# A depth-64 second score product on alternating halves of the TensorE array, in a Perceiver layer on Trainium2

## The chip, the core and the metric

The kernel runs on one core of a Trainium2 chip. The metric is the device time of one execution in microseconds (us), lower is better. The core's engines run beside each other, each through its own queue in order, and meet through semaphores: TensorE (PE in the profile; its weight loads are shown apart as PEld), VectorE (DVE), ScalarE (ACT), GpSimd (POOL) and SyncE (SP), which issues most of the DMAs. TensorE multiplies a stationary operand (the weights, up to 128 rows of depth by 128 columns) with a moving one of up to 512 columns and writes to PSUM, which has eight banks of 512 float32 columns.

## What is computed

The reference is one layer of a Perceiver: cross-attention of 128 tokens to a context of 2048 rows for each of 8 batches, a self-attention whose weights are normalised 20 times over rows and columns, and a mixture of 8 experts. The change lies in the cross-attention:

```python
B, T, S, D, H, DK = 8, 128, 2048, 512, 16, 64
q = einsum('btd,dhk->bthk', layernorm(x), Wq) + bq
k = einsum('bsd,dhk->bshk', ctx, Wk) + bk
v = einsum('bsd,dhk->bshk', ctx, Wv) + bv
scores = einsum('bshk,bthk->bhts', k, q / sqrt(DK))
probs = softmax(scores, axis=-1)
x = x + einsum('bthk,hkd->btd', einsum('bhts,bshk->bthk', probs, v), Wo) + bo
```

## The kernel before

Four functions run one after another: `prepare` (queries, split weights), `cross_attention` (from about 82 to 2455 us), `self_attention` and `experts`. Products are made in float32r, TensorE's fast form of float32, which keeps fewer bits. So each operand is split into a high part (the value rounded to float32r) and a low part (the rest), and a full product is hi x hi + lo x hi + hi x lo.

In `cross_attention`, SyncE brings in context tiles, weights and queries; TensorE turns the context (L200) and makes keys and values of one group of four heads, the "fills" (L210 for values, L218 for keys), while the scores (L246), the transposes of the probabilities (L257) and their product with the values (L270) of the group before are made in between. All of it is one queue on TensorE, whose order is written out in `batch`: for each of the 128 heads (8 batches of 16) four rounds j, each with a transpose, a weighing and a fill, and in the second round the scores of the next head. In the last group of the last batch there are no fills. Two banks of PSUM (`pJ`) take the fills in turn, four (`pS`) hold one head's scores, 128 tokens by 2048 keys.

What leaves the fills: ScalarE writes a fill's high part to SBUF (L340 for values, L345 for keys, with the key bias added), and VectorE subtracts that from the fill and writes the low part (L422, L429). `keys` has for each of the four heads of a group 2048 columns; its rows 0 to 63 hold the high part of the key's 64 numbers, rows 64 to 127 the low part. A key fill holds 512 columns of two heads, one in the rows 0 to 63 of PSUM and one in rows 64 to 127.

`q` holds a head's queries twice, in rows 0 to 63 and again in rows 64 to 127, the high part at `q[:, i, 0, :]`, the low part at `q[:, i, 1, :]`. `score` makes, for each chunk c of 512 keys, a product with the high queries and a product with the low ones, both of depth 128 and into the same bank. The first gives q_hi x k_hi + q_hi x k_lo, the second q_lo x k_hi + q_lo x k_lo. After the eighth product the semaphore `scored` goes up, on which VectorE's row maximum (L437) waits, and then ScalarE's exponentials (L354).

The key bias is brought in once, at the start of the stage, by one DMA that stands ahead of the context tiles on SyncE's queue (L167), turned so that each of 64 rows holds 16 numbers.

One place elsewhere matters for the argument. In `self_attention`, L949 makes bursts of twelve products of depth 128 with 512 columns, and between them L974 makes the scores of four heads of depth 64, all four heads either in rows 0 to 63 or all in rows 64 to 127 (`h = 2 * k + n % 2`). They are plain float32, for which TensorE runs two instructions a product, so that a burst shows eight. And in `experts`, L1711 and L1712 transpose tokens in turn, 128 rows and 33 rows deep.

## Time and profile before

| | us |
|---|---|
| median of 3 runs | 3434.3 |
| lowest, highest | 3432.9, 3434.4 |
| span of the profiled execution | 3434.5 |
| TensorE busy (matmul) | 3120.0, 91% |
| VectorE busy | 1999.4, 58% |
| ScalarE busy | 1595.7, 46% |

The span is the time from the first to the last instruction of one profiled execution; it lies within 0.2 us of the median of the timed runs, so it can be set against them directly. A matmul's record lasts from its start to the end of its last result, so records of successive products overlap, and what a product costs in a row of them is read from start to start. "Idle before" an instruction is the engine's idle time ahead of it, with what ended it; "issue" there means that the profile shows nothing it waited for.

### The profile page before, as it was taken

The page shows a single profiled execution, that of the slowest core. Times are in us where ns is not written, and L with a number is a line of the kernel's source. Part 1 is how long each engine was busy: PE and PEld are TensorE (multiplying, and loading weights), DVE is VectorE, ACT ScalarE, POOL GpSimd, SP SyncE. Part 2 cuts the span into 40 slices and gives each one's busy share as a digit, 9 for nine tenths or more (in the row PEclk, how much of TensorE's full clock was granted, in tenths as well). Part 3 has the DMA queues.
Part 4 walks back from the last instruction along what each step waited for, and adds up shares of the span by engine and source line. Part 5 has one row for each costly group of instructions (what it writes and reads, how often), then busy time and mean ns, then how long its engine had stood idle before and what let it go on. Part 6 is the DMA issues. An engine that isn't in the chain of part 4 may idle for free. (4 is left out here: it accounts for less than half of the span.)

```text
span 3434.5 us, 68244 instructions
## 1 busy us (share of the span) xinstructions
PE 3120.0 (91%) x25686; PEld 2788.1 (81%) x25686; DVE 1999.4 (58%) x3501; ACT 1595.7 (46%) x3187; POOL 191.5 (6%) x102
## 2 busy tenths in 40 slices
PE   6899999999999999999999999999689499868886
PEld 5799888889888988888898888899547399858886
DVE  5455655555565555556555555655424788657774
ACT  3355555555555554555455455555412600045563
POOL 0000000000000000000000000000040400122222
PEclk9899999999999999999999999999899555768897
DMA  7311211121121121112112211211260000066663
GB/s 300 112 37 49 71 55 43 60 61 46 45 74 48 43 74 48 49 43 76 52 37 71 62 43 44 71 37 37 53 144 1 16 1 0 1 212 211 210 209 108
DMA packets 233795, 253.60 MB, mean 74 GB/s; under 512 B 21256, under 2 KB 168872, under 8 KB 233024
## 3 DMA queue, kind: packets, MB, share of 16 engines
q1 hardware_dynamic: 231968, 241.79, 22.6%
q0 software_dynamic: 1280, 4.20, 0.4%
q8 instruction: 159, 2.61, 0.3%
q10 hardware_dynamic: 288, 4.19, 0.3%
q14 instruction: 100, 0.82, 0.1%
HBM read 215.42 MB, written 34.70 MB: 73 GB/s over the span
## 5 line engine op out<-in xcount | busy, mean ns | idle before, releaser
L210 PE MATMUL fills<-wv_group,ctxT_hi 128*128 128x256 f32 x4096 | 804.3, 290 | 1.1 <-DVE ctxT_lo L414 0.6
L218 PE MATMUL fills<-ctxT_hi,wk_pairs 128*128 128x512 f32 x2048 | 694.2, 400 | 1.1 <-DVE keys L429 0.7
L210 PEld LDWEIGHTS fills<-wv_group,ctxT_hi 128*128 128x128 f32 x4096 | 663.9, 194 | 10.2 <-DVE ctxT_lo L414 7.1
L429 DVE SCALAR_TENSOR_TENSOR keys<-fills,bk,keys 64x512 fp32r<-64x512 f32 x512 | 383.5, 749 | 414.5 <-ACT keys L345 410.8
L210 PE MATMUL fills<-wv_group,ctxT_lo 128*128 128x256 f32 x2048 | 584.1, 285 | 0.0
L345 ACT ACTIVATE keys<-fills,bk 64x512 fp32r<-64x512 f32 x512 | 350.5, 684 | 418.2 <-PE fills L218 414.9
L218 PEld LDWEIGHTS fills<-ctxT_hi,wk_pairs 128*128 128x128 f32 x2048 | 386.5, 189 | 80.6 <-DVE ctxT_lo L414 2.1
L422 DVE TENSOR_TENSOR values<-fills,values 128x512 fp32r<-128x512 f32 x256 | 177.1, 692 | 446.0 <-ACT values L340 446.0
L466 DVE TENSOR_TENSOR probsT<-probsT_ps,probsT 128x512 fp32r<-128x512 f32 x504 | 348.6, 692 | 104.0 <-ACT probsT L377 94.2
L218 PE MATMUL fills<-ctxT_lo,wk_pairs 128*128 128x512 f32 x1024 | 401.0, 392 | 0.0
L210 PEld LDWEIGHTS fills<-wv_group,ctxT_lo 128*128 128x128 f32 x2048 | 397.6, 194 | 1.9
L340 ACT CAST values<-fills 128x512 fp32r<-128x512 f32 x256 | 150.1, 586 | 506.0 <-PE fills L210 506.0
L270 PE MATMUL o_ps<-probsT,values 128*128 128x256 f32 x2048 | 345.9, 291 | 24.5 <-DVE probsT L466 17.6
L377 ACT CAST probsT<-probsT_ps 128x512 fp32r<-128x512 f32 x504 | 296.0, 587 | 135.4 <-PE probsT_ps L257 129.7
L270 PEld LDWEIGHTS o_ps<-probsT,values 128*128 128x128 f32 x2048 | 287.2, 191 | 81.0 <-DVE probsT L466 46.0
L354 ACT ACTIVATE probs<-scores,neg_max 128x512 f32<-128x512 f32 x512 | 349.1, 692 | 3.6 <-DVE neg_max L437 3.5
L257 PE MATMUL probsT_ps<-ident,probs 128*128 128x128 f32 x2016 | 307.9, 275 | 40.6 <-issue 36.7
L437 DVE TENSOR_REDUCE neg_max<-scores 128x1 f32<-128x2048 f32 x128 | 292.5, 2285 | 31.5 <-PE scores L246 31.4
L246 PE MATMUL scores<-keys,q 128*128 128x512 f32 x1024 | 270.8, 407 | 0.0
L257 PEld LDWEIGHTS probsT_ps<-ident,probs 128*128 128x128 f32 x2016 | 234.7, 141 | 44.1 <-issue 39.4
L218 PEld LDWEIGHTS fills<-ctxT_lo,wk_pairs 128*128 128x128 f32 x1024 | 194.0, 189 | 34.9
L246 PEld LDWEIGHTS scores<-keys,q 128*128 128x128 f32 x1024 | 185.4, 191 | 34.1
(231 smaller groups left out, 3825.5 us busy)
## 6 DMA issues: line engine op xcount, KB each, us to landing
e_raw<-in_L_ffn_W SPq DMA_DIRECT2D x64, 1024.0 KB, 5.2
ctx_stage<-in_ctx SPq DMA_DIRECT2D x128, 256.0 KB, 2.8
wv_group<-wv_split SPq DMA_DIRECT2D x64, 512.0 KB
wk_pairs<-wk_split SPq DMA_DIRECT2D x128, 256.0 KB, 3.2
q<-q_split SPq DMA_DIRECT2D x256, 64.0 KB, 2.6
q_split<-p_qb SPq DMA_DIRECT2D x16, 512.0 KB, 3.7
o_parts<-o_half SPq DMA_DIRECT2D x128, 64.0 KB, 1.6
a_ua<-o_parts SPq DMA_DIRECT2D x32, 256.0 KB, 7.7
```

The source lines that it names most:

```text
L210: last = nc.tensor.matmul(pJ[:, bank[0], 256 * k:256 * k + 256], c[:, t, s:s + P], wv[:, w, t, :], start=t + n == 0, stop=t == DT - 1 and ...
L218: last = nc.tensor.matmul(pJ[:, bank[0], :], wk[:, p, w, t, :], c[:, t, 512 * j:512 * j + 512], start=t + n == 0, stop=t == DT - 1 and n == 2)
L246: last = nc.tensor.matmul(pS[:, 512 * c:512 * c + 512], q[:, i, n, :], keys[:, i, 512 * c:512 * c + 512], start=n == 0, stop=n == 1)
L257: last = nc.tensor.transpose(turned_bank(alone, j)[:, k, :], probs[:, P * (4 * j + k):P * (4 * j + k) + P], ident[:, :])
L270: last = nc.tensor.matmul(pO[:, 0:2 * P], values[:, g % 2, s, i, :], probsT[:, j % 2, k, :, :].rearrange("p n t -> p (n t)"), start=s == 0 ...
L345: last = nc.scalar.activation(keys[0:DK, x, 512 * j:512 * j + 512], pJ[DK * a:DK * a + DK, bk_, :], ACT.Identity, bias=bk_sb[:, 4 * g + x: ...
L354: nc.scalar.activation(probs[:, 512 * c:512 * c + 512], pS[:, 512 * c:512 * c + 512], ACT.Exp, bias=neg_max[:, h % 2:h % 2 + 1], accum_out ...
L377: nc.scalar.copy(probsT[:, j % 2, :, 0, :], turned_bank(not more, j)).then_inc(pt_hi, 1)
L422: nc.vector.tensor_tensor(values[:, g % 2, n:n + 2, :, DK:2 * DK], pJ[:, bk_, :].rearrange("p (s h k) -> p s h k", s=2, h=4), values[:, g ...
L429: last = nc.vector.scalar_tensor_tensor(out=keys[DK:P, x, 512 * j:512 * j + 512], in0=pJ[DK * a:DK * a + DK, bk_, :], scalar=bk_sb[:, 4 * ...
L437: nc.vector.tensor_reduce(neg_max[:, h % 2:h % 2 + 1], pS[:, :], AX.X, ALU.max, negate=True).then_inc(maxed, 1)
L466: nc.vector.tensor_tensor(probsT[:, j % 2, :, 1, :], turned_bank(not more, j), probsT[:, j % 2, :, 0, :].bitcast(F32), ALU.subtract).then_ ...
```

## The change

The first product of each chunk, with the high queries, stays as it is, but all four of them are issued first. The second product, with the low queries, has depth 64: it takes only the rows in which the high part of the keys lies, so that q_lo x k_lo is no longer added. For this the high part lies in rows 0 to 63 for the chunks 0 and 2 and in rows 64 to 127 for the chunks 1 and 3, with the low part in the other half. ScalarE and VectorE write it so, and the bias has to be there in both halves, for which a second DMA brings it to rows 64 to 127. The four products of depth 64 so lie in turn in the lower and the upper half of the array's rows, each into its own bank.

```diff
@@ cross_attention @@
-        bk_sb = sb("bk", [DK, XH], F32)
+        bk_sb = sb("bk", [P, XH], F32)
...
+        def hi_rows(j):
+            return slice(DK * (j % 2), DK * (j % 2) + DK)
+
+        def lo_rows(j):
+            return hi_rows(j + 1)
...
-                sp.dma_start(bk_sb[:, :], bk.rearrange("h k -> k h")).then_inc(bias_in, 16)
+                for u in range(2):
+                    sp.dma_start(bk_sb[DK * u:DK * u + DK, :], bk.rearrange("h k -> k h")).then_inc(bias_in, 16)
@@ score @@
                 for c in range(NCH):
-                    for n in range(2):
-                        last = nc.tensor.matmul(pS[:, 512 * c:512 * c + 512], q[:, i, n, :],
-                                                keys[:, i, 512 * c:512 * c + 512], start=n == 0, stop=n == 1)
+                    nc.tensor.matmul(pS[:, 512 * c:512 * c + 512], q[:, i, 0, :],
+                                     keys[:, i, 512 * c:512 * c + 512], start=True, stop=False)
+                for c in range(NCH):
+                    r = hi_rows(c)
+                    last = nc.tensor.matmul(pS[:, 512 * c:512 * c + 512], q[r, i, 1, :],
+                                            keys[r, i, 512 * c:512 * c + 512], start=False, stop=True)
                 last.then_inc(scored, 1)
@@ fill_hi_vk @@
-                    last = nc.scalar.activation(keys[0:DK, x, 512 * j:512 * j + 512], pJ[DK * a:DK * a + DK, bk_, :],
-                                                ACT.Identity, bias=bk_sb[:, 4 * g + x:4 * g + x + 1])
+                    last = nc.scalar.activation(keys[hi_rows(j), x, 512 * j:512 * j + 512], pJ[DK * a:DK * a + DK, bk_, :],
+                                                ACT.Identity, bias=bk_sb[hi_rows(j), 4 * g + x:4 * g + x + 1])
@@ fill_lo_vk @@
-                        out=keys[DK:P, x, 512 * j:512 * j + 512], in0=pJ[DK * a:DK * a + DK, bk_, :],
-                        scalar=bk_sb[:, 4 * g + x:4 * g + x + 1],
-                        in1=keys[0:DK, x, 512 * j:512 * j + 512].bitcast(F32), op0=ALU.add, op1=ALU.subtract)
+                        out=keys[lo_rows(j), x, 512 * j:512 * j + 512], in0=pJ[DK * a:DK * a + DK, bk_, :],
+                        scalar=bk_sb[hi_rows(j), 4 * g + x:4 * g + x + 1],
+                        in1=keys[hi_rows(j), x, 512 * j:512 * j + 512].bitcast(F32), op0=ALU.add, op1=ALU.subtract)
```

ScalarE and VectorE wait for 32 in place of 16 on `bias_in`.

TensorE's queue around the scores of a head before, as the built program has it. `probsT_ps` are the transposes, `fills` the products behind them:

```order
L257 MATMUL probsT_ps<-ident,probs 128x128 x4
L243 REGISTER_ALU
L246 MATMUL scores<-keys,q 128x512 x8
L229 REGISTER_ALU
L210 MATMUL fills<-wv_group,ctxT_hi 128x256
L210 MATMUL fills<-wv_group,ctxT_lo 128x256
```

And now (line numbers of the changed kernel):

```order
L267 MATMUL probsT_ps<-ident,probs 128x128 x4
L250 REGISTER_ALU
L252 MATMUL scores<-keys,q 128x512 x4
L256 MATMUL scores<-keys,q 128x512 x4
L236 REGISTER_ALU
L217 MATMUL fills<-wv_group,ctxT_hi 128x256
L217 MATMUL fills<-wv_group,ctxT_lo 128x256
```

The eight products stand in the same place; they have become four of L252 and four of L256, with the neighbours unchanged.

SyncE's queue at the start of the stage before:

```order
L127 UNCONDITIONAL_BRANCH
L167 DMA bk<-in_L_xattn_bk 64x16x1
L125 DMA ctx_stage<-in_ctx 128x512 x6
L117 DMA wv_group<-wv_split 128x4x256 x2
L125 DMA ctx_stage<-in_ctx 128x512 x10
```

And now:

```order
L133 UNCONDITIONAL_BRANCH
L174 DMA bk<-in_L_xattn_bk 64x16x1 x2
L131 DMA ctx_stage<-in_ctx 128x512 x6
L123 DMA wv_group<-wv_split 128x4x256 x2
L131 DMA ctx_stage<-in_ctx 128x512 x10
```

There is one more bias load, ahead of all context tiles.

## Rows read from the trace of the kernel before

**Rows 1.** The page: span, and each engine's busy time, share and instructions.

```profile
span 3434.5 us, 68244 instructions
...
PE 3120.0 (91%) x25686; PEld 2788.1 (81%) x25686; DVE 1999.4 (58%) x3501; ACT 1595.7 (46%) x3187; POOL 191.5 (6%) x102
```

**Rows 2.** Windows: the stretch, each engine's busy time, granted clock, DMA share, GB/s.

```profile
core 0: us, PE busy (x) PEld busy (x) DVE busy (x) ACT busy (x) POOL busy (x), PEclk, DMA share, GB/s
151.00:2430.00 2279.00, 2196.86 (x14366) 1971.28 (x14364) 1295.44 (x1855) 1211.98 (x2482) 0.00 (x0) 0.99 0.18 53
```

**Rows 3.** Groups of TensorE, 151 to 2430 us: busy, mean ns | idle before, releaser.

```profile
L210 PE MATMUL fills<-wv_group,ctxT_hi 128*128 128x256 f32 x3968 | 779.7, 290 | 0.5
L218 PE MATMUL fills<-ctxT_hi,wk_pairs 128*128 128x512 f32 x2001 | 679.0, 400 | 0.5
...
L270 PE MATMUL o_ps<-probsT,values 128*128 128x256 f32 x1980 | 331.3, 290 | 16.4 <-DVE probsT L466 9.8 <-issue 0.6
L257 PE MATMUL probsT_ps<-ident,probs 128*128 128x128 f32 x1984 | 301.7, 274 | 37.6 <-issue 36.7 <-ACT probs L354 0.8
L246 PE MATMUL scores<-keys,q 128*128 128x512 f32 x1000 | 262.5, 405 | 0.0
L200 PE MATMUL fills<-ident,ctx_stage 128*128 128x128 f32 x448 | 69.5, 277 | 24.8 <-DVE keys L429 23.4
```

**Rows 4.** Timeline of one head's scores: start, us, engine, line, form, count.

```profile
1500.75 2.09 PE L246 MATMUL scores<-keys,q 128*128 128x512 f32 x8
...
1501.06 0.19 PEld L246 LDWEIGHTS scores<-keys,q 128*128 128x128 f32 x1
...
1501.06 0.63 PE L246 MATMUL scores<-keys,q 128*128 128x512 f32 x2
1501.29 0.19 PEld L246 LDWEIGHTS scores<-keys,q 128*128 128x128 f32 x1
...
1502.67 0.28 PE L210 MATMUL fills<-wv_group,ctxT_hi 128*128 128x256 f32 x1
1502.68 0.19 PEld L210 LDWEIGHTS fills<-wv_group,ctxT_lo 128*128 128x128 f32 x1
1502.79 0.28 PE L210 MATMUL fills<-wv_group,ctxT_lo 128*128 128x256 f32 x1
```

**Rows 5.** Timeline around one burst of L974, products and weight loads.

```profile
2610.24 0.39 PE L949 MATMUL b_pw<-b_xT,s_wp 128*128 128x512 f32 x1
2610.56 0.96 PEld L974 LDWEIGHTS b_pL<-s_k,s_q 64*128 64x128 f32 x8 [0.36 <-issue]
2610.56 1.04 PE L974 MATMUL b_pL<-s_k,s_q 64*128 64x128 f32 x7
...
2611.44 0.27 PE L974 MATMUL b_pL<-s_k,s_q 64*128 64x128 f32 x1
...
2611.64 0.53 PEld L949 LDWEIGHTS b_pw<-b_xT,s_wp 128*128 128x128 f32 x3
...
2611.98 0.40 PE L949 MATMUL b_pw<-b_xT,s_wp 128*128 128x512 f32 x1
```

**Rows 6.** Timeline, the bursts of L949 and L974 in turn.

```profile
2614.65 1.16 PE L974 MATMUL b_pL<-s_k,s_q 64*128 64x128 f32 x8
2615.73 3.08 PE L949 MATMUL b_pw<-b_xT,s_wp 128*128 128x512 f32 x12
2618.75 1.16 PE L974 MATMUL b_pL<-s_k,s_q 64*128 64x128 f32 x8
```

**Rows 7.** Instructions that write or read the bias: ns min/median/max, first and last start.

```profile
L345 ACT ACTIVATE keys<-fills,bk x512: 679/685/689, 136.5 to 2428.3; 64x512 fp32r<-64x512 f32 x171
L429 DVE SCALAR_TENSOR_TENSOR keys<-fills,bk,keys x512: 743/750/756, 137.9 to 2429.8; 64x512 fp32r<-64x512 f32 x171
```

**Rows 8.** The stage's start: the timeline, then windows of one microsecond.

```profile
81.53 0.73 SPq L167 DMA_DIRECT2D bk<-in_L_xattn_bk  x1
82.32 2.07 SPq L125 DMA_DIRECT2D ctx_stage<-in_ctx  x4
...
85.28 1.12 PE L316 MATMUL fills<-ident,ctx_stage 128*128 128x128 f32 x4 [8.79 <-DMA ctx_stage<-in_ctx]
...
83.00:84.00 1.00, 0.00 (x0) 0.00 (x0) 0.00 (x0) 0.00 (x0) 0.00 (x0) 0.50 0.90 57
84.00:85.00 1.00, 0.00 (x0) 0.00 (x0) 0.00 (x0) 0.00 (x0) 0.00 (x0) 0.50 0.78 258
```

**Rows 9.** Timeline of the experts' row transposes, 128 and 33 rows in turn.

```profile
3120.54 0.33 PE L1711 MATMUL f_ph<-ident,f_eb 128*128 128x128 f32 x1
...
3120.80 0.25 PE L1712 MATMUL f_ph<-ident,f_eb 33*128 33x33 f32 x1
...
3120.98 0.33 PE L1711 MATMUL f_ph<-ident,f_eb 128*128 128x128 f32 x1
```

More of the change, by code:

```diff
@@ L396, in _ @@
             act.sem_inc(o_copied, 1)
-            act.wait_ge(bias_in, 16)
+            act.wait_ge(bias_in, 32)
             for u in range(ST):
@@ L485, in _ @@
             dve.sem_inc(scale_out, 16)
-            dve.wait_ge(bias_in, 16)
+            dve.wait_ge(bias_in, 32)
             for u in range(ST):
```

## The prediction

> **What bounds the kernel now.** I read the page first, for the engines' shares of the span [rows 1]. TensorE is busy 91% of it, VectorE 58%, ScalarE 46%; but a share over the whole span mixes stages, so the table of windows comes next [rows 2]. Cross-attention, where the change lies, runs from about 82 to 2455 us. From 151 to 2430 us TensorE is busy 2197 of 2279 us, the granted clock stands at 0.99 of full speed (the 2.4 GHz level), VectorE has 43% of the time free and the DMA engines are used to 18%. TensorE sets the time there. The groups by line for the same stretch say how strictly: the score products (L246) have no idle time before them at all, the fill products (L210, L218) 1 us in 9000 products, and what idle time there is (some 80 us) stands before the transposes and the weighing (L257, L200, L270), which the change leaves as they are [rows 3]. So each nanosecond put into or taken out of the scores' stretch of TensorE's queue moves everything behind it, and I count it in full. The chain that ended last covers only the final 19 us and says nothing about this stage, so I don't use it.
>
> One head's scores can be read off the timeline [rows 4]. Eight 512-column products start at 1500.75, the first still waiting for its weights; the second starts at 1501.06 and the first fill product behind them at 1502.67. That is (1502.67 - 1501.06) / 7 = 0.230 us a product. Each product has its own weight load, and it starts with the product before (loads at 1501.06 and 1501.29, products at the same times), so it is hidden.
>
> **Part 1: the four full products.** They keep all 128 rows. Now they come first and go to four banks in turn, with equal weights, still loaded each time (the changed program has as many instructions). Before, the step to another bank cost no more than the one to the same bank: 0.230 is the mean over both. Cost: nothing.
>
> **Part 2: the four half products.** Depth 64 shortens nothing by itself: a product's duration follows its columns, which stay 512. The gain must come from two products on different halves of the rows running together. Four steps of 0.230 are what there is to win, 0.92 us a head at most before prices.
>
> The price is changing between the whole array and half of it. The trace of before has no 512-column half product, but it has half products of the same depth: the self-attention scores (L974), bursts of eight 64-row instructions between twelve 128-row 512-column ones (L949) [rows 5]. There, the last full product starts at 2610.24, and the next weight load starts only at 2610.56 (0.32 later) instead of together with it; "issue" is named as the cause of the 0.36 us before it, so no data was missing. The load then stands open: the last of the eight products starts at 2611.44 and their step is 0.11, so the first was really under way at 2611.44 - 7 x 0.11 = 2610.67, 0.42 after the last full one in place of 0.23. **Going in: 0.19 lost.** On the way back the last half product starts at 2611.44, the second full one at 2611.98, so the first was under way at 2611.98 - 0.23 = 2611.75: 0.31 after it in place of 0.11. **Coming out: 0.20 lost.** The pattern as a whole agrees: from burst to burst 4.10 us [rows 6]. The step of L949 is (3.08 - 0.40 - 0.10) / 11 = 0.234, its last record and the open load taken off, that of L974 likewise (1.16 - 0.27 - 0.10) / 7 = 0.113; 12 and 8 of them make 3.71, so 0.39 a round trip. Both ways the load starts some 0.07 before the record of the product ahead ends, so it waits for the array to empty; a 512-column product's record is 0.12 longer than those of L974 (0.39 against 0.27), which makes the way out 0.31 + 0.12 = 0.43 after the last product begins. I take 0.42 for both ways, with 0.02 a head for their error.
>
> Then the sum for one head, from the start of the fourth full product to the start of the first fill product behind:
> before: 5 x 0.23 = 1.15 us.
> after: 0.42 (in) + three steps between the half products + 0.42 (out).
> The three steps are what no row shows. Bound above: 0.23 each, one product after another as now, 0.69. Bound below: the two of a pair together, the pairs 0.23 apart, 0.23 in all. I take the middle case: the second of a pair starts as soon as its weights are in, 0.11 after the first (the step of L974, and the 0.11 to 0.12 of the 256-column fill products [rows 4], is the nearest row for how fast one load follows another), while products of one half stay 0.23 apart. The starts are then 0, 0.11, 0.23, 0.34. Why this side: within L974's bursts each load starts under the running product ahead [rows 5], so loads aren't what would hold the second half product back; and its rows, its weights and its bank are not those of the running one.
> 0.42 + 0.34 + 0.42 = 1.18, against 1.15: **+0.03 us a head, 128 heads: +3.8 us.** The pairing wins 0.35 us and the two changes cost 0.38.
>
> The Trainium skill, "TensorEngine Tiling (Array Packing)", section Key Properties, holds that changing the tiling mode drains the engine, which the 0.39 above shows, and that separate tiles load and multiply in parallel, which no row here shows; it promises up to twofold speed for depth 64. By the doubling alone, without drains, the change would win 2 x 0.23 x 128 = 59 us.
>
> **Part 3: the keys' layout.** ScalarE (L345) and VectorE (L429) write the same 64 x 512 pieces, in odd chunks to the exchanged halves. Already now either reads one half of PSUM and writes another (half the heads lie in rows 64 to 127 of the fills), at 685 and 750 ns in the median [rows 7] with records that lie within 13 ns of each other. Cost: nothing, and both engines wait far more than they work there.
>
> **Part 4: the second bias load.** On SP's queue a second DMA like L167 stands ahead of the first context tiles. The issue takes 0.73 us, and the next starts 0.79 after the first [rows 8]; TensorE waits 8.79 us for those tiles, so this comes in full. Its 1024 pieces of 4 bytes kept the DMA engines 90% busy for one microsecond, against 78% in the next one at over four times the bytes. Between 0.8 and 1.8 us, once: I take 1.3.
>
> Sum: 3434.5 (the span; the median of the runs is 3434.3, so there is nothing to speak of around it) + 3.8 + 1.3 = 3439.6; **3439.5 us**, +0.15%.
>
> **The rivals.**
> *One after another.* Products on different halves don't overlap; the steps are 0.23. 0.42 + 0.69 + 0.42 = 1.53, +0.38 a head: +49 +1.3, **3485 us**, slower. For it: every 512-column product in this trace takes its 0.23, whatever ran before it. Against: all of them use the same rows as the one ahead. It decides as soon as the step after the first half product exceeds 0.11 by much.
> *Pairs in step.* Loads for the two halves also run side by side. 0.42 + 0.23 + 0.42 = 1.07, -0.08 a head: -10 + 1.3, **3426 us**, faster. The Trainium skill, "TensorE: Matmul & The Clock Gate", Part 3, section The mechanism, draws it so, with starts 4 ns apart. Against: within the bursts of the scores, of L949 and of L974 no load starts less than 0.11 after the one before it [rows 4, 5].
> *Cheap changes.* In the experts' row transposes a 128-row instruction alternates with a 33-row one (L1711, L1712) [rows 9]; a round trip takes 0.44 where two transposes in a row without a change take 0.22 (0.11 each, as every load-paced step here), so a change costs 0.11, not 0.19. With that, 0.16 less a head than forecast: -20.5, **3419 us**, faster. Against: these products are short, ours are the size of L949.
> *A half's load waits for that half's product.* Then the third half product starts 0.42 after the first and the last 0.53 after it: 0.42 + 0.53 + 0.42 = 1.37, +0.22 a head, +28 + 1.3, **3464 us**. The same page, section What overlaps and what doesn't, says that a load overlaps with running products only when the row group differs. The trace speaks against it: the loads at 1501.06 and 1501.29 start with a product on the same 128 rows, and in L974's bursts with one on the same 64.
> *Every change of half empties the array* like a change of mode. Three steps of 0.42: 2.10 in all, +0.95 a head, +122, **3557 us**. L974's bursts never change halves (the heads of one burst are all even or all odd), so nothing here excludes it.
> *Half products that are slower in themselves*, since L974's are another form: somewhere above 3485.
>
> **How the numbers follow.** Forecast 0.36; one after another 0.25; pairs in step 0.15; cheap changes 0.09; every change empties 0.07; load waits 0.05; slower in itself 0.03. About 0.2% (6.9 us) is what a measurement of this kernel can tell from no change. Of the forecast's 0.36, 0.03 lies over that line, since 0.02 us a head more is enough. Faster: 0.15 + 0.09 = 0.24. Same: 0.33. Slower: 0.03 + 0.25 + 0.07 + 0.05 + 0.03 = 0.43. The signs are mixed, so the likeliest case's own range stands beside it: 3436 to 3443, 0.02 us a head either way and the bias between its bounds. The whole range goes from the cheap changes to one after another, 3418 to 3486; outside are the two last, 0.10.
>
> **What the profile after would show.** In the timeline, the first half product's load starts 0.32 after the last full product, and the first fill's load as long after the last half product: if together, the change costs nothing. The starts of the four half products decide between the cases: 0.11, 0.12, 0.11 apart (forecast), 0.23 each (one after another), near 0, 0.23, 0 (pairs), 0.42 each (emptied every time). From a head's second product to the first fill it is 1.61 now; it should be two steps of 0.23 and then 1.18, 1.64. The group of L345 and L429 should keep 685 and 750 ns, and the first transposes should start about 1.3 us later than 85.28. What would make me wrong: a clock below 0.99 in the stretch, or new idle time before L210 or L218.

## The result, and the profile after

| | runs | median us | lowest, highest |
|---|---|---|---|
| before | 9 | 3432.9 | 3428.2, 3434.8 |
| changed | 9 | 3424.6 | 3417.7, 3430.2 |

The ratio is 0.9977, with a 95% interval of 0.9967 to 0.9987: 4 to 11 us faster, where 5 us slower was forecast. On another chip the same two kernels came to 3429.6 and 3427.1, ratio 0.9990 (0.9980 to 1.0001). Over both it is a gain of about 5 us. The second interval just includes no change at all; that the gain is real rests on the timelines of the heads below, more than on the medians.

The page of the changed kernel, to be set against [rows 1]; the groups of TensorE from 151 to 2430 us against [rows 3] (busy, mean ns | idle before):

```profile
span 3428.5 us, 68245 instructions
...
PE 3111.2 (91%) x25686; PEld 2718.6 (79%) x25686; DVE 1998.6 (58%) x3501; ACT 1604.3 (47%) x3187; POOL 191.4 (6%) x102
```

```profile
L217 PE MATMUL fills<-wv_group,ctxT_hi 128*128 128x256 f32 x3968 | 783.8, 290 | 0.5
L225 PE MATMUL fills<-ctxT_hi,wk_pairs 128*128 128x512 f32 x2009 | 689.6, 404 | 0.5
...
L252 PE MATMUL scores<-keys,q 128*128 128x512 f32 x504 | 148.5, 416 | 0.0
L256 PE MATMUL scores<-keys,q 64*128 64x512 f32 x502 | 92.5, 446 | 0.0
L207 PE MATMUL fills<-ident,ctx_stage 128*128 128x128 f32 x448 | 70.3, 279 | 24.7 <-DVE keys L439 23.4
```

The score products were busy for 262.5 us in [rows 3] and are for 241.0 now (148.5 + 92.5), while the fills behind them have more: 689.6 in place of 679.0 for one of the key groups (with 8 more in the window), since the first of each burst has the wait for its weights in its record. So busy time doesn't show the gain; the timeline does. One head's scores, products and loads, as in [rows 4]:

```profile
1482.50 0.76 PEld L252 LDWEIGHTS scores<-keys,q 128*128 128x128 f32 x4
1482.53 1.17 PE L252 MATMUL scores<-keys,q 128*128 128x512 f32 x4
...
1483.63 0.30 PEld L256 LDWEIGHTS scores<-keys,q 64*128 64x128 f32 x4 [0.36 <-issue]
1483.63 0.73 PE L256 MATMUL scores<-keys,q 64*128 64x512 f32 x4
1484.29 0.19 PEld L217 LDWEIGHTS fills<-wv_group,ctxT_hi 128*128 128x128 f32 x1 [0.37 <-issue]
1484.29 0.38 PE L217 MATMUL fills<-wv_group,ctxT_hi 128*128 128x256 f32 x1
...
1484.51 0.28 PE L217 MATMUL fills<-wv_group,ctxT_lo 128*128 128x256 f32 x1
```

Narrower windows of the same place take the groups apart:

```profile
1483.31 0.39 PE L252 MATMUL scores<-keys,q 128*128 128x512 f32 x1
...
1483.63 0.18 PEld L256 LDWEIGHTS scores<-keys,q 64*128 64x128 f32 x2 [0.36 <-issue]
...
1483.73 0.19 PEld L256 LDWEIGHTS scores<-keys,q 64*128 64x128 f32 x2
...
1483.96 0.40 PE L256 MATMUL scores<-keys,q 64*128 64x512 f32 x2
```

The fourth full product starts at 1483.31. The first load of the short ones starts 0.32 later, and with it, 3 ns apart in the trace, the second: two loads lie in 0.18 us, the length of one. The loads of the second pair come together at 1483.73, as the first pair gets under way. The products of the second pair start together at 1483.96, 0.33 after the records of the first (0.23 after they were under way), and the first fill's load comes 0.33 behind them. The second fill product is at 1484.51, so the first was under way at 1484.39. From the fourth full product to there it is 1.08 us, where it was 1.15.

Everywhere in the 128 heads the load before the short products stands open for the same cause:

```profile
L256 PEld LDWEIGHTS scores<-keys,q x512: 182/186/331, 155.0 to 2448.4; 64*128 64x128 f32 x171
...
  issue: 46.9, 128
```

That is 46.9 / 128 = 0.37 us of an idle load path a head, against 0.36 at L974 [rows 5].

**Where the 6.0 us between the two profiled spans lie.** Read from the starts of the scores of heads 1, 125 and 128: the first came at 154.00 in place of 151.21 (+2.8, the stage's start); over the 124 heads between, 6.8 were gained; the last three took 1.0 less; and what follows the last scores took 1.0 less, which the change doesn't touch. +2.8 - 6.8 - 1.0 - 1.0 = -6.0. Of the 6.8 about 1.6 are no gain of the change: in the first batch of before the clock fell once more, at 177 us, and one head took 18.57 us for it where the changed kernel's took 16.95. Nor are the 1.0 of the last three heads: they took 37.1 us before and 36.1 changed, with the clock at the 1.2 GHz level for 6.8 and for 3.4 us of them, and 35.7 in the run with only the order changed (e1 below), whose products are all full. The gain a head is not even. Starts of the scores of five heads in a row, the same ones in both kernels, and the time between them:

| head of the batch | 2 | 3 | 4 | 5 | 6 |
|---|---|---|---|---|---|
| before, start | 1346.68 | 1363.68 | 1380.56 | 1397.89 | 1415.21 |
| changed, start | 1345.71 | 1362.68 | 1379.52 | 1396.85 | 1414.15 |
| before, to the next | 17.00 | 16.88 | 17.33 | 17.32 | |
| changed, to the next | 16.97 | 16.84 | 17.33 | 17.30 | |

Behind the scores of heads 2 and 3 stands a value fill, behind those of 4 and 5 a key fill. The first keep 0.03 to 0.05 us, the others nearly nothing. Part of where it goes can be seen. Before the change a key fill ran on in the rhythm of the scores; its products of before:

```profile
1519.55 0.39 PE L218 MATMUL fills<-ctxT_hi,wk_pairs 128*128 128x512 f32 x1
...
1522.05 0.39 PE L218 MATMUL fills<-ctxT_hi,wk_pairs 128*128 128x512 f32 x1
```

and of the changed kernel:

```profile
1518.40 0.40 PE L225 MATMUL fills<-ctxT_lo,wk_pairs 128*128 128x512 f32 x1
1518.63 0.62 PE L225 MATMUL fills<-ctxT_hi,wk_pairs 128*128 128x512 f32 x2
1519.10 0.39 PE L225 MATMUL fills<-ctxT_lo,wk_pairs 128*128 128x512 f32 x1
...
1520.69 0.39 PE L225 MATMUL fills<-ctxT_hi,wk_pairs 128*128 128x512 f32 x1
```

Eleven steps in 2.50 us are 0.227 each. Behind the short products the first steps are 0.23 to 0.24 (0.70 for the first three) and only later 0.227; 0.02 us of the 0.05 goes there. Over all batches, from the second score product to the twelfth product of the key fill behind, such a stretch took 4.10 to 4.11 us before; now it takes 4.07 in heads 8, 9 and 12, but 4.10 in head 4 (4.12 when the kernel was run again), where the slower steps last longer and take nearly all of the gain. The two key fills that follow in the same head take up to 0.02 more (medians).

The slower steps are not the emptying's own. The trace of before has them too, in the key fills behind the transposes. The first product of such a fill is under way at 1523.19 (1523.42 - 0.23), 0.12 us behind the last transpose at 1523.07, and the transposes' own step is 0.11, so nothing was emptied there:

```profile
1523.42 0.39 PE L218 MATMUL fills<-ctxT_lo,wk_pairs 128*128 128x512 f32 x1
...
1524.81 0.39 PE L218 MATMUL fills<-ctxT_lo,wk_pairs 128*128 128x512 f32 x1
...
1525.71 0.39 PE L218 MATMUL fills<-ctxT_hi,wk_pairs 128*128 128x512 f32 x1
```

Six steps in 1.39 us are 0.232 each, the next four 0.225. The eight full score products of before have steps of 0.230 as well, and the fill behind them ran on at 0.227; the short products interrupt that burst, and the fill begins a new one. Why the first steps of a burst are slower, and why by more in some heads than in others, no run here settles.

### The profile page after: what moved, and what is told of

Its sections match the earlier page's. It is cut to its first block and busy times, and to the rows that moved or that the text cites. A ratio compares the mean times of both kernels' runs of the same rounds, so it can differ in the third digit from the quotient of the medians.

```text
span 3428.5 us, 68245 instructions
## 1 busy us (share of the span) xinstructions
PE 3111.2 (91%) x25686; PEld 2718.6 (79%) x25686; DVE 1998.6 (58%) x3501; ACT 1604.3 (47%) x3187; POOL 191.4 (6%) x102
## 5 line engine op out<-in xcount | busy, mean ns | idle before, releaser
L225 PE MATMUL fills<-ctxT_hi,wk_pairs 128*128 128x512 f32 x2048 | 702.3, 404 | 1.1 <-DVE keys L439 0.7
L439 DVE SCALAR_TENSOR_TENSOR keys<-fills,bk,keys 64x512 fp32r<-64x512 f32 x512 | 383.9, 750 | 413.4 <-ACT keys L355 409.7
L355 ACT ACTIVATE keys<-fills,bk 64x512 fp32r<-64x512 f32 x512 | 349.6, 683 | 410.0 <-PE fills L225 406.7
L280 PE MATMUL o_ps<-probsT,values 128*128 128x256 f32 x2048 | 346.3, 292 | 24.7 <-DVE probsT L476 18.3
L1715 PE MATMUL f_py<-f_h,e_w 128*128 128x324 f32 x512 | 154.6, 384 | 44.2 <-DVE f_pre L1842 44.2
L867 POOL TENSOR_TENSOR a_us<-a_ua 128x1024 f32<-128x1024 f32 x8 | 18.7, 2343 | 2494.9 <-DMA a_ua<-o_parts 2494.9
```

The lines of the kernel that those rows point to most:

```text
L225: last = nc.tensor.matmul(pJ[:, bank[0], :], wk[:, p, w, t, :], c[:, t, 512 * j:512 * j + 512], start=t + n == 0, stop=t == DT - 1 and n == 2)
L280: last = nc.tensor.matmul(pO[:, 0:2 * P], values[:, g % 2, s, i, :], probsT[:, j % 2, k, :, :].rearrange("p n t -> p (n t)"), start=s == 0 ...
L355: last = nc.scalar.activation(keys[hi_rows(j), x, 512 * j:512 * j + 512], pJ[DK * a:DK * a + DK, bk_, :], ACT.Identity, bias=bk_sb[hi_rows ...
L439: last = nc.vector.scalar_tensor_tensor(out=keys[lo_rows(j), x, 512 * j:512 * j + 512], in0=pJ[DK * a:DK * a + DK, bk_, :], scalar=bk_sb[h ...
L1715: nc.tensor.matmul(out[:, 0:2 * CAPP], hi, rows.rearrange("p n s -> p (n s)"), start=start, stop=False)
```

## The experiments

Theory after the result (**pairs and emptyings**): two short products on different halves run at the same time, loads included, which wins 2 x 0.23 us a head; each change between the whole and half the array empties it and leaves a load open, 0.19 us a time and twice a head; 0.46 - 0.38 is what stays. Rivals: the gain comes from the new order of the products; a product of depth 64 is cheaper in itself; the changes cost less than at L974; the gain is chance. Times are those of the runs on the same chip, the kernel before beside them. The short name behind each heading (e1 and so on) is the run's.

**Only the order (e1).**

```diff
-                for c in range(NCH):
-                    for n in range(2):
+                for n in range(2):
+                    for c in range(NCH):
```

> The kernel before with only the order changed: four products with the high queries, then four with the low ones, all of depth 128. Theory (the gain of the changed kernel is two half products running at once, less two emptyings of the array per head): the steps stay 0.23 us, no load stands open, the time is that of before within 3 us. Rival (the gain comes from grouping the products by weights, or from changing banks at each step): 6 to 8 us faster than before, as the changed kernel.

3430.6 against 3429.6 us, ratio 1.0001 (0.9992 to 1.0010). The steps are as before: eight products from 1487.26, the fill behind at 1489.20, 1.94 us as in [rows 4] (1.92). The order gives nothing.

```profile
1487.26 2.10 PE L246 MATMUL scores<-keys,q 128*128 128x512 f32 x8
1489.20 0.28 PE L210 MATMUL fills<-wv_group,ctxT_hi 128*128 128x256 f32 x1
```

**Short products, all on one half of the rows (e2).**

```diff
         def hi_rows(j):
-            return slice(DK * (j % 2), DK * (j % 2) + DK)
+            return slice(0, DK)
 
         def lo_rows(j):
-            return hi_rows(j + 1)
+            return slice(DK, P)
```

> The changed kernel without the alternation: all four short products take rows 0 to 63, where the high keys then lie for every chunk. Theory: no two run at once, so the four start 0.23 us apart, the load before the first and the one behind the last still stand open; 0.42 + 0.69 + 0.42 - 1.15 = +0.38 us a head against before, +49 us, and 2 us for the second bias load: some 3484 us. Rival (a product of depth 64 is cheaper in itself, or the array begins the next one early whatever its rows): within 10 us of the changed kernel.

3489.8 against 3429.6 us, ratio 1.0177 (1.0160 to 1.0195). Its timeline, loads and products:

```profile
1485.42 0.76 PEld L256 LDWEIGHTS scores<-keys,q 64*128 64x128 f32 x4 [0.36 <-issue]
1485.42 1.19 PE L256 MATMUL scores<-keys,q 64*128 64x512 f32 x4
...
1486.54 0.50 PE L225 MATMUL fills<-ctxT_hi,wk_pairs 128*128 128x512 f32 x1
```

From the first short product to the first fill 1.12 us, where the changed kernel has 0.66: 0.46 more, two steps of 0.23. So depth 64 alone wins nothing, and the alternation of halves wins all that is won. The emptyings are there in the same size (0.36, issue). Against before the heads take 0.38 to 0.47 more, the expected 0.38 and the loss of rhythm of the key fills. The four loads lie in 0.76 us, in step with the products on their own rows, so a load does run under a product of the same half.

**One short product alone (e3).** The kernel before, with its eighth product at depth 64.

```diff
                     for n in range(2):
-                        last = nc.tensor.matmul(pS[:, 512 * c:512 * c + 512], q[:, i, n, :],
-                                                keys[:, i, 512 * c:512 * c + 512], start=n == 0, stop=n == 1)
+                        r = slice(0, DK) if c == NCH - 1 and n else slice(0, P)
+                        last = nc.tensor.matmul(pS[:, 512 * c:512 * c + 512], q[r, i, n, :],
+                                                keys[r, i, 512 * c:512 * c + 512], start=n == 0, stop=n == 1)
```

> The kernel before (order, layout and bias load as they were), with one of a head's eight products, the last, at depth 64 in rows 0 to 63. It leaves out the low queries times the low keys for the last chunk. Theory (each change between whole and half array empties it and leaves a weight load open, 0.19 us each way): the product itself takes its 0.23 us, +0.39 us a head, +50 us: some 3483 us. Rival (a change costs less for a lone product, as the 0.11 of the row transposes): +0.22 us a head, +28 us.

3480.9 against 3429.2 us, ratio 1.0152 (1.0112 to 1.0192): +52 us for one product in eight that does less.

```profile
1484.06 0.18 PEld L247 LDWEIGHTS scores<-keys,q 64*128 64x128 f32 x1 [0.36 <-issue]
1484.49 0.19 PEld L218 LDWEIGHTS fills<-ctxT_hi,wk_pairs 128*128 128x128 f32 x1 [0.25 <-issue]
```

In the median over the heads with key fills, the second fill product comes 2.239 us after the second score product, before 1.838: 0.40 for a round trip, read off with nothing else changed. The rival of cheap changes (0.22) falls.

**Two round trips a head (e5).**

```diff
-                for c in range(NCH):
-                    nc.tensor.matmul(pS[:, 512 * c:512 * c + 512], q[:, i, 0, :],
-                                     keys[:, i, 512 * c:512 * c + 512], start=True, stop=False)
-                for c in range(NCH):
-                    r = hi_rows(c)
-                    last = nc.tensor.matmul(pS[:, 512 * c:512 * c + 512], q[r, i, 1, :],
-                                            keys[r, i, 512 * c:512 * c + 512], start=False, stop=True)
+                for pair in ((0, 1), (2, 3)):
+                    for c in pair:
+                        nc.tensor.matmul(pS[:, 512 * c:512 * c + 512], q[:, i, 0, :],
+                                         keys[:, i, 512 * c:512 * c + 512], start=True, stop=False)
+                    for c in pair:
+                        r = hi_rows(c)
+                        last = nc.tensor.matmul(pS[:, 512 * c:512 * c + 512], q[r, i, 1, :],
+                                                keys[r, i, 512 * c:512 * c + 512], start=False, stop=True)
```

> The changed kernel with the scores in two rounds: two full products, one pair of short ones, two full, one pair. The arithmetic is the same, there are four changes between whole and half array in place of two. Theory (0.19 us a change): +0.38 us a head against the changed kernel, +49 us. Rival (the emptying hides in part behind the pair): less than +25 us.

3479.1 against 3429.2 us, ratio 1.0147 (1.0115 to 1.0178): 50 us more than before and 51 more than e4 on the same chip, whose time is the changed kernel's: 0.40 a head. Nothing of it hides behind the pairs:

```profile
1497.35 0.19 PEld L257 LDWEIGHTS scores<-keys,q 64*128 64x128 f32 x2 [0.35 <-issue]
...
1497.77 0.30 PEld L253 LDWEIGHTS scores<-keys,q 128*128 128x128 f32 x2 [0.24 <-issue]
...
1498.44 0.19 PEld L257 LDWEIGHTS scores<-keys,q 64*128 64x128 f32 x2 [0.36 <-issue]
...
1498.86 0.19 PEld L225 LDWEIGHTS fills<-ctxT_hi,wk_pairs 128*128 128x128 f32 x1 [0.24 <-issue]
```

**Pairs broken up in the queue (e4).**

```diff
-                for c in range(NCH):
+                for c in (0, 2, 1, 3):
                     r = hi_rows(c)
```

> The changed kernel with the short products in the order of chunks 0, 2, 1, 3, so that the rows are low, low, high, high. Theory (the queue is served in order, and only neighbours on different halves run together): starts at 0, 0.23, 0.23, 0.46; +0.23 us a head against the changed kernel, +30 us. Rival (the engine looks further ahead and still makes two pairs): the changed kernel's time.

3428.2 against 3429.2 us, ratio 0.9993 (0.9981 to 1.0004), the time of the changed kernel (0.9990 on the other chip); the theory's part on order fell. The row of the four short products and the fill behind:

```profile
1484.97 0.73 PE L256 MATMUL scores<-keys,q 64*128 64x512 f32 x4
1485.63 0.39 PE L217 MATMUL fills<-wv_group,ctxT_hi 128*128 128x256 f32 x1
```

0.66 us again, though the queue has low, low, high, high. The starts in its trace are 0, 0.007, 0.34, 0.34, with the second 7 ns behind the first in place of 3. As two products on one half can't start 7 ns apart (0.23 in the run above), the second to start must be the third of the queue.

**Three and one (e13).** To see which product starts when, and how far ahead the engine looks:

```diff
         def hi_rows(j):
-            return slice(DK * (j % 2), DK * (j % 2) + DK)
+            return slice(DK * (j == 3), DK * (j == 3) + DK)
 
         def lo_rows(j):
-            return hi_rows(j + 1)
+            return slice(DK * (j != 3), DK * (j != 3) + DK)
```

> The changed kernel with the high keys of the chunks 0, 1 and 2 in rows 0 to 63 and only those of chunk 3 in rows 64 to 127, so that three short products in a row take the lower half and the fourth the upper. In e4_pairs_broken the order low, low, high, high cost nothing, with starts at 0, 0.01, 0.34, 0.34 us. Theory A (each half is served for itself, and a product passes by those that wait for the other half): starts at 0, 0.01, 0.34, 0.57. Theory B (a product passes by one that waits, not by two): starts at 0, 0.34, 0.34, 0.57. Either way the lower half is busy for three products: +0.23 us a head, +29 us on the changed kernel, some 3455 us.

3458.8 against 3426.8 us, ratio 1.0093 (1.0064 to 1.0123); heads 2 to 12 of a batch take 17.30 us in place of the changed kernel's 17.07, the 0.23 expected. Two windows of its timeline, the second with the two last products alone:

```profile
1504.91 0.51 PE L256 MATMUL scores<-keys,q 64*128 64x512 f32 x2
...
1505.25 0.39 PE L256 MATMUL scores<-keys,q 64*128 64x512 f32 x1
...
1505.48 0.39 PE L256 MATMUL scores<-keys,q 64*128 64x512 f32 x1
```

Starts at 0, 0.01, 0.34, 0.57: theory A. And the record that raises the semaphore `scored`, which stands on the last product of the program, is in all 128 heads the second to start, 0.01 us behind the first. The fourth product has gone past two that wait for the other half. Still VectorE isn't let in too early: in all 128 heads the trace has the semaphore's rise 0.02 us behind the end of the last short product to run, not of the record that carries it. The maximum starts at 1505.92 here, and in no head sooner than 0.045 us after that end.

```profile
1505.92 2.29 DVE L447 TENSOR_REDUCE neg_max<-scores 128x1 f32<-128x2048 f32 x1 [0.52 <-PE scores L256]
```

**The changed kernel again (e8).**

> The changed kernel again, beside the others on the same chip. Theory: 6 to 8 us faster than before, ratio 0.998; per head -0.055 us in the scores, +2 us at the start. Rival (the first measurement's difference is chance): ratio 1.000.

3427.1 against 3429.6 us, ratio 0.9990 (0.9980 to 1.0001), 12 and 29 runs. The head's timeline is the same to a few ns (in the median 1.789 us from the second score product to the second product of a key fill; 1.784 in the first profile, 1.838 before). So the shorter heads are not chance, though the ratio by itself leaves that open. What differs from run to run lies elsewhere, and the timelines show where.

**The bias out of the way (e7, then e12).** Both bias loads go behind the first key weights, with the waits of ScalarE and VectorE before the first value fill.

```diff
-            with nc.allow_non_contiguous_dma(reason="the bias, once"):
-                for u in range(2):
-                    sp.dma_start(bk_sb[DK * u:DK * u + DK, :], bk.rearrange("h k -> k h")).then_inc(bias_in, 16)
             for u in range(NS):
                 ctx_load(sp, 0, u)
...
             wk_load(sp, 0, 1)
+            with nc.allow_non_contiguous_dma(reason="the bias, once"):
+                for u in range(2):
+                    sp.dma_start(bk_sb[DK * u:DK * u + DK, :], bk.rearrange("h k -> k h")).then_inc(bias_in, 16)
             sp.wait_ge(filled, ST + 8)
...
-            act.wait_ge(bias_in, 32)
             for u in range(ST):
                 fill_hi_ctx(u, u % 2, u)
+            act.wait_ge(bias_in, 32)
```

> The changed kernel with both bias loads issued after the first key weights instead of ahead of the first context tiles, and with ScalarE and VectorE waiting for them only before the first value fill. Theory: each bias load ahead of the tiles holds them up by 0.8 to 2 us, and TensorE waits for them; the first context transposes start at about 84.5 us (before 85.28, changed kernel 87.31), and the time is 2 to 3 us below the changed kernel's. Rival (later tiles and weights are bound by the DMA's rate, so that the start is made up or lost again by the first fill): the first transposes are earlier, but the first key fill is not, and the time is the changed kernel's.

3423.2 against 3429.6 us, ratio 0.9985 (0.9973 to 0.9996). The first context transposes start at 84.27 us as the theory has it, 2.6 before those of the changed kernel beside it. But the first key fill is only 0.35 earlier, and part of the cause is my own edit, a wait that it made:

```profile
116.64 0.39 PE L217 MATMUL fills<-wv_group,ctxT_hi 128*128 128x256 f32 x1 [1.24 <-DVE values L432]
```

VectorE waited for a bias that the value fills don't use. The waits then went to `if m == 8:` in the loop over the first fills, the first key fill:

> As e7_late_bias, but ScalarE and VectorE wait for the bias only before the first key fill, its first use; in e7 they waited before the first value fill, behind which TensorE stood idle for 1.24 us. Theory: that wait is gone, the first key fill starts 2 us or more before that of the changed kernel (136.35 and 134.36 in its two profiles), the time is 2 to 3 us below it. Rival: the clock, which rises only some time after dense work begins, gives the start back, and the difference stays under 1 us.

3419.6 against 3427.6 us, ratio 0.9976 (0.9967 to 0.9986). The wait is gone. The first key fill starts at 134.09, against 136.35 and 134.36 in the changed kernel, hardly below the lower of the two, so only the ratio speaks for a gain, and its interval overlaps that of the changed kernel. What the second bias load costs can be read better over all profiles: the first transposes start at 85.28, 86.00, 86.34 and 86.39 in the four kernels with one load ahead, mean 86.0, and at 86.41 to 87.63, mean 86.9, in the seven with two. +0.9 us.

**The loop written out (e9 from the kernel before, e10 from the changed one).** In the kernels before and after, the turns of TensorE's loop over the batches cost idle time with the cause issue [rows 3], and the clock with it. The loop makes seven batches, so it turns six times, and each turn has two idle stretches of about 3 us; in the waits of TensorE from 151 to 2430 us that is:

```profile
PE probsT_ps L257 <- issue: 36.7, 12, 3.4
```

For a ruler without that, in both kernels:

```diff
-            if batches > 1:
-                with pe.Fori(0, batches - 1) as b:
-                    batch(b, False)
+            for b in range(batches - 1):
+                batch(b, False)
             batch(batches - 1, True)
```

> The kernel before with TensorE's loop over the batches written out (the other engines keep theirs). At each turn of that loop TensorE stands idle twice for about 3 us with the cause issue, and its clock falls for 7 to 10 us, by amounts that differ from batch to batch (the first head of a batch takes 24.5 to 26.3 us where the one of the last batch takes 17.5). If the turn of the loop is the cause, those 7 turns lose their 7 to 9 us each, 50 to 60 us in all, some 3375 us; if it is the new batch's own waits, nothing changes. It serves as a quieter ruler for the next run.

> The changed kernel with TensorE's loop written out in the same way, to be set against e9_before_unrolled. Theory from the timelines: 64 heads with value fills behind the scores keep 0.05 us of gain, 64 with key fills keep 0.02 to 0.03, because their 512-column products run at 0.231 to 0.236 us a step after an emptying and at 0.227 after unbroken work: 4.5 us in all, less 2 us for the start: 2 to 3 us below e9. Rival (all of 0.055 a head is kept and the rest was the clock's doing): 5 us below e9.

Against 3427.6 for the kernel before, the first came to 3397.6 (ratio 0.9907, 0.9892 to 0.9922), the second to 3394.1 (0.9900, 0.9885 to 0.9915). The 36.7 us of idle time before the transposes are gone:

```profile
L257 PE MATMUL probsT_ps<-ident,probs 128*128 128x128 f32 x1972 | 297.5, 273 | 0.8 <-ACT probs L353 0.8
```

Written out, the loop is worth 30 us, not 50 to 60. There are six turns, not seven; the head at each falls from 24.5 to 26.3 us to 19.3 to 20.2, where TensorE now waits some 2.1 us for VectorE, and the one behind it takes 18.3 in place of 17.0. In the timelines that is 27 us. Another 7 come from heads away from the turns: 42 heads with a key fill behind the scores take 17.16 us in place of 17.33.

What TensorE waits for at a turn, the profile shows beside it, in the packets of the queues that bring instructions. One of these queues, from 151 us to 2430 in the kernel before and to 2380 with the loop written out:

```profile
q8 instruction: 135, 2.21, 0.4%
```

```profile
q8 instruction: 115, 1.88, 0.3%
```

In each of the 12 idle stretches just one packet of 16 KB lies on it: it starts 0.1 to 0.5 us after TensorE falls idle and takes 0.9 to 1.5 us, and TensorE goes on 1.2 to 1.8 us after its end. The stretches go with the loop. So the wait at a turn is most likely one for instructions; no run varied their number alone.

Between the two kernels written out the change is worth 3.4 us in the medians of four runs each, with intervals that overlap; heads 3 to 12 of each batch take 17.05 us in the first and 17.01 in the second. (Head 2 is left out: behind a turn the clock falls in it in six of six batches of the first and in four of six of the second.) The direction is that of the theory; the size between 2 and 5 us stays undecided by this pair.

The timelines do show what makes single runs scatter by more than 10 us. In the profile of before a batch (the second to the seventh) takes 294.0 to 297.0 us, in that of after 293.4 to 297.0, and the extra 1.6 to 3.4 comes from two places: the turn of the loop, where the granted clock is at the 1.2 GHz level for 7 or 10 us, and the thirteenth head of a batch (23.2 or 24.8 us), where TensorE waits twice for 1.67 us and the clock falls to that level for 3.4 us in some batches and not in others. In the changed kernel two batches fell so, in its repetition three. As much lies behind the cross-attention, in stages that no edit touches: from the start of the last scores to the end it is 972.6 to 982.4 us over the fourteen profiles, 982.4 in that of before and 981.3 in that of after.

**All three edits (e11).** Short products in pairs, the late bias, the loop written out:

> e12_late_bias_keys with TensorE's loop written out: the three edits together. Theory: the sum of the single ones, 2 to 3 us below e10_after_unrolled, the fastest of all. Rival: the edits overlap at the start, equal to e10.

3392.9 against 3427.6 us, ratio 0.9891 (0.9876 to 0.9906): the fastest kernel here, 35 us below before, of which the loop has 30. Against e10 the intervals overlap.

Not tried: all three partial products (high x high, high x low, low x high) at depth 64. Products of one chunk would then go from both halves into one bank, and by e13 their place in the queue doesn't order them.

## Why the prediction was wrong

**The step that failed** is the middle one of the three-step sum, the start of the second product of a pair. I put it 0.11 us behind the first, and so the last start at 0.34. The starts are 0, 0.003, 0.23, 0.23: the loads of two halves run side by side as the products do. The step in the text reads "the nearest row for how fast one load follows another", and those rows are all loads onto the same rows of the array. They bound a load behind a load on its own rows and said nothing about the other half. That is 0.34 - 0.23 = 0.11 us a head too much, 14 us in all, which turned -9 into +5. The lower end of my own bounds, 0.23, was the value, and the rival that used it, *pairs in step* at 0.15, gave 3426 for 3424.6 measured. The Trainium skill, "TensorE: Matmul & The Clock Gate", Part 3, section The mechanism, has starts some 4 ns apart on different row groups; 3 were measured. With no row against it for two halves, that deserved more than 0.15. That its 3426 came so near is in part luck: it has 10 us of gain in the heads, where 5.4 are kept, and the first pair of medians shows 3 to 4 us more than the timelines bear out (below).

**The price of the changes was right.** The rows give 0.43 into the short products where I wrote 0.42, inside the error that I allowed. 0.42 into the short products and 0.42 out of them, both within 0.01 in the trace after (load 0.32 and 0.33 behind the last product), 0.40 a round trip in e3 and e5 against 0.39 from L949 and L974. Reading it off another stage of the same kernel, with the same order of shapes, worked; the 0.22 of the row transposes, with their shorter products, did not carry over. "TensorEngine Tiling (Array Packing)", Key Properties, of the Trainium skill, says that changing mode drains the engine; this is its price here.

**Depth and order were right**: nothing from depth 64 by itself (e2), nothing from the order (e1).

**The rivals**: *one after another* is what e2 does, 3490 where I gave 3485. *A load waits for its half's product* falls: the second pair's loads start at 1483.73, under the running first pair, and those of e2 likewise. The section What overlaps and what doesn't on the page "TensorE: Matmul & The Clock Gate" of the Trainium skill, by which a load overlaps running products only when the row group differs, doesn't hold in this trace. *Every change of half empties the array* falls by the same rows.

**Counting each nanosecond in full** was not quite right. The scores' stretch got 0.054 us shorter to the second fill product (1.838 to 1.784), but heads 2 to 12 of a batch only 0.04 (17.12 to 17.08), since the key fills behind lose their rhythm. I had named new idle time as the risk; what came is slower steps without any idle time. No row that I used shows it, but the trace of before does, in the first steps of the key fills behind the transposes. (The 1 us of idle time before the fills, on which counting in full rested, is in 6000 products, not 9000 [rows 3].)

**The bias load** was put at 1.3 us, between 0.8 and 1.8; 2.0 in the first pair of profiles and 0.9 over eleven. **The keys' layout** cost nothing (L355 683 ns and L439 750, against 685 and 750 in [rows 7]).

**What a measurement can tell**: the change was -0.23% on one chip and -0.10% on the other, on both sides of the line of 0.2%. Over the timelines it is worth 5.4 us in the heads (per batch 11 x 0.04 + 3 x 0.08, times 8), less 0.9 at the start for the bias load: 4.5 us. The other differences between the first two profiles are scatter.

## What to carry to other kernels

Two products of depth 64 on different halves of the rows are free of each other, loads included, so a pair costs one product; but each excursion from full-depth work costs 0.40 us, nearly two 512-column products, so a single pair an excursion loses, two pairs win 0.05 us, and by the same steps I estimate 0.23 more for each further pair. Before such an edit, look for a place in the same trace where the shapes already change, and read the price off it; and ask of each row that is to bound a new overlap whether it shares the very resource that the new case doesn't share. Where a gain is a few us in thousands, compare the starts of the same instructions in two timelines first, then the medians.

## What the runs showed that was not expected

- Products of the two halves start independently of their order in the queue: the fourth passed two that waited for the other half (e13), and the semaphore on it still rose 0.02 us after the end of the last of the four.
- Two weight loads for different halves start 3 ns apart and take 0.18 us together; on the same rows they follow each other by 0.11 us at best.
- 512-column products run at 0.23 to 0.24 us a step at the start of a burst and at 0.227 later in it; an interruption of a long burst costs that again.
- The six turns of TensorE's loop over the batches, 294 to 297 us apart, cost some 27 us of the kernel's 3430: 6.1 us of idle time each with the cause issue, in two stretches that each hold one 16 KB packet of an instruction queue, and a clock at the 1.2 GHz level behind them.
